# Cross-attention on one core: queries and keys stacked over partitions by DMA, one product per head, denominators inverted in a compact tile

## What was changed

Context comes in already transposed from the host (with the columns of Wq, Wk, bq, bk and the rows of Wo permuted there), two batches at a time. Queries and keys are projected in their natural layout, written high and low to DRAM, and read back as stacks: for a pair of heads, 96 partitions that hold query parts (hi, lo, hi) against key parts (hi, hi, lo), and two more rows for the maxima and their selector. So one product replaces two for each head's transposed scores, POOL's masking disappears, and the row maxima's score units have 2x240 columns in two products. Values and a one beside each of them make numerator and denominator in one product. ACT copies these out of PSUM; DMA gathers the denominators to 64x64, DVE inverts them at the head of the next step, DMA spreads them over the partitions again and moves the odd heads; POOL multiplies. The maxima rows go by DMA into the stack, issued first in SyncE's step. The pipeline has two more steps ahead and two more behind.

```diff
+            def maxima_stacked(b, r, par):
+                sp.wait_ge(m_ready, b + 1)
+                for e in range(2):
+                    sp.dma_start(q_stack[STACK + e:STACK + e + 1, r].bitcast(F32), m_row[e:HEADS:2, par].bitcast(F32)).then_inc(m_landed[par], 16)
+            def queries_saved(b, par):
+                sp.wait_ge(q_lo, b + 1)
+                sp.dma_start(q_dram[par].rearrange("l c p s -> p l c s"), q_nat[:].bitcast(F32)).then_inc(q_saved[par], 16)
+            def queries_stacked(r, par, nth):
+                sp.wait_ge(q_saved[par], 16 * nth + 16)
+                for block, part in enumerate((0, 1, 0)):
+                    sp.dma_start(q_stack[block * ROWS:(block + 1) * ROWS, r].bitcast(F32),
+                                 q_dram[par, part].rearrange("c (j x) s -> x (c j) s", x=ROWS)).then_inc(q_landed[par], 16)
+            def keys_stacked(pair, par):
+                sp.wait_ge(k_saved, 16 * pair + 16)
+                for block, part in enumerate((0, 0, 1)):
+                    rows = k_dram[par, part].rearrange("c (j x e) k -> e x (c j) k", e=2, j=4)
+                    for e in range(2):
+                        sp.dma_start(k_stack[block * ROWS + e:(block + 1) * ROWS:2, par, :, e].rearrange("x j b k -> x j (b k)").bitcast(F32),
+                                     rows[e]).then_inc(k_landed[par], 16)
+            def denominators(b, par):
+                sp.wait_ge(od_first, b + 1)
+                sp.wait_ge(od_second, b + 1)
+                sp.dma_start(den_c[:, par, :],
+                             od[1:P:ROWS, par].rearrange("j g c (q t) -> j (g c q) t", t=HALF)).then_inc(den_landed[par], 16)
+            def odd_heads_moved(par, nth):
+                sp.wait_ge(den_landed[par], 16 * nth + 16)
+                sp.dma_start(od[1:P:2, par, 0], od[0:P:2, par, 1]).then_inc(o_moved[par], 16)
+            def reciprocals_spread(b, par, nth):
+                sp.wait_ge(r_saved[par], 16 * nth + 16)
+                for g in range(2):
+                    sp.dma_start(r_rows[g:P:2, par].rearrange("p c s -> p (c s)"),
+                                 r_dram[par, :, g].unsqueeze(1).to_broadcast([4, DK, CH * SEQ])).then_inc(r_landed[par], 16)
...
+            def step(i, r, turn):    # SyncE
+                par, other = r % 2, 1 - r % 2
+                if exists(i, -1):
+                    maxima_stacked(i - 1, slot(r, -1), other)
+                if exists(i, -3):
+                    reciprocals_saved(i - 3, other)
+                    odd_heads_moved(other, halved(r, turn, -3))
+                if exists(i, 1) and r % 2 == 1:
+                    keys_saved(halved(r, turn, 1), ((r + 1) // 2) % 2)
+                if exists(i, -1) and exists(i, 3):
+                    sp.wait_ge(xres_ready, i)
+                    load_x(i + 3, slot(r, 3))
+                if r % 2 == 0 and exists(i, 4):
+                    sp.wait_ge(ct_lo, halved(r, turn, 2) + 1)
+                    load_ctx(i + 4)
+                if exists(i, -4):
+                    store(i - 4, r)
+                if exists(i, -3):
+                    reciprocals_spread(i - 3, other, halved(r, turn, -3))
+                if exists(i, 1):
+                    queries_saved(i + 1, other)
+                if exists(i, 1) and r % 2 == 1:
+                    keys_stacked(halved(r, turn, 1), ((r + 1) // 2) % 2)
+                if exists(i, -2):
+                    denominators(i - 2, par)
+                if exists(i, 1):
+                    queries_stacked(slot(r, 1), other, halved(r, turn, 1))
...
-                    pe.matmul(dst, kh_hi[:, par, c, h, j], q_ops[:, par, c, h, 0], start=True, stop=False)
-                    last = pe.matmul(dst, kh_lo[:, par, c, h, j], q_ops[:, par, c, h, 1], start=False, stop=True)
+                    last = pe.matmul(bank[B_ST[p % 2]][0:KEYS, e * SEQ:(e + 1) * SEQ], k_stack[:, r // 2, p, e, r % 2],
+                                     q_stack[:, r, p], start=True, stop=True)
...
+                for e in range(2):
+                    j = 2 * half_u + e
+                    last = pe.matmul(bank[B_S[u % 2]][:, e * 2 * KEYS:(e + 1) * 2 * KEYS].rearrange("p (e k) -> p e k", e=2),
+                                     q_stack[0:STACK, r, j, t * P:(t + 1) * P],
+                                     k_stack[0:STACK, slot_k, j, :, r % 2], start=True, stop=True)
...
+                for g in range(2):
+                    for j in range(4):
+                        last = pe.matmul(bank[B_O[c]][ROWS * j:ROWS * (j + 1), g * SEQ:(g + 1) * SEQ],
+                                         v_one[0:KEYS, r, c * HC + 2 * j + g].rearrange("k d o -> k (d o)"),
+                                         probs[0:KEYS, c, 2 * j + g], start=True, stop=True, tile_position=(0, ROWS * j))
...
+            def heads_kept(b, par, c, done):   # ACT
+                act.activation(od[:, par, :, c], bank[B_O[c]].rearrange("p (g s) -> p g s", g=2), ACT.Copy).then_inc(done, 1)
+            def max_rows(b, par, nth):         # ACT
+                act.activation(m_row[:, par], bank[B_MT][0:HEADS, 0:SEQ], ACT.Copy).then_inc(m_ready, 1)
+            def normalised_output(b, par, nth):   # POOL
+                pool.tensor_tensor(o_f[:], od[:, par, 0], r_rows[:, par], ALU.mult).then_inc(norm_done, 1)
-                dve.reciprocal(r_den[:, c], bank[B_O[c]][:, SEQ:2 * SEQ]).then_inc(rden_h, 1)
+                dve.reciprocal(rden_c[:, par, :], den_c[:, par, :]).then_inc(rden_b, 1)
```

More of the change, by code:

```diff
@@ L40 @@
 PAIRS = HEADS // 2
+ROWS = 32
+BLOCKS = 3
+STACK = BLOCKS * ROWS
 GT = 4
@@ L183, in build @@
         x_loaded = [sem(f"x_loaded{i}") for i in range(RING)]
-        ctx_loaded = [sem(f"ctx_loaded{i}") for i in range(RING)]
         x2_stored = [sem(f"x2_stored{i}") for i in range(RING)]
+        ctx_loaded, k_saved = sem("ctx_loaded"), sem("k_saved")
+        q_saved, q_landed, k_landed, m_landed, den_landed, o_moved, r_saved, r_landed = (
+            [sem(f"{n}{i}") for i in range(2)]
+            for n in ("q_saved", "q_landed", "k_landed", "m_landed", "den_landed", "o_moved", "r_saved", "r_landed"))
         x2b_loaded = [sem(f"x2b_loaded{i}") for i in range(2)]
@@ L212, in batches, with halved, turned @@
         def batches(eng, step):
-            for i in range(RING):
-                step(i, i, 0)
-            with eng.Fori(1, BATCH // RING - 1) as j:
+            for i in range(-2, 2 * RING):
+                step(i, i % RING, i // RING)
+            with eng.Fori(2, BATCH // RING - 1) as j:
                 for k in range(RING):
                     step(j * RING + k, k, j)
-            for i in range(BATCH - RING, BATCH + 3):
+            for i in range(BATCH - RING, BATCH + 5):
                 step(i, i % RING, i // RING)
-        def own(h):
-            return slice(h * HALF, (h + 1) * HALF)
+        def halved(r, turn, n):
+            return turn * 2 + (r + n) // 2
+        def turned(r, turn, n):
+            return turn + (r + n) // RING
         PAIR_OF_BANKS = (2, 4, 6, 4)
@@ L305, in _ @@
+            batches(sp, step)
             for r in range(RING):
@@ L401, in keys_low @@
[L401 to L408, removed]
@@ new lines, in step @@
+            def step(i, r, turn):
+                par, other = r % 2, 1 - r % 2
+                if exists(i, -1):
+                    residual_base(i - 1, slot(r, -1), turned(r, turn, -1))
+                if exists(i, 2):
+                    rstd(i + 2, par)
+                    first_normalised(i + 2, par, slot(r, 2))
+                if r % 2 == 0 and exists(i, 2):
+                    context_low(halved(r, turn, 2), ((r + 2) // 2) % 2)
+                if exists(i, -3):
+                    normalised_output(i - 3, other, halved(r, turn, -3))
+                    o_low(i - 3)
@@ L534, in q_high, with context_high @@
[L534 to L544 removed]
+            def context_high(pair, par):
+                act.wait_ge(ctx_loaded, 16 * pair + 16)
+                if later(pair, 2):
+                    act.wait_ge(v_done, pair * 2 - 2)
+                act.activation(ctxT_hi[:, par], ctx_t[:], ACT.Copy).then_inc(ct_hi, 1)
@@ new lines, in queries_high, with keys_high @@
+            def queries_high(b, before, nth):
+                act.wait_ge(q_done, b + 1)
+                if later(b, 1):
+                    act.wait_ge(q_saved[before], 16 * nth + 16)
+                for c in range(CH):
+                    last = act.activation(q_nat[:, 0, c], bank[B_Q][:, c * SEQ:(c + 1) * SEQ], ACT.Identity, bias=bq_c[:, c:c + 1])
+                last.then_inc(q_hi, 1)
+            def keys_high(pair):
+                act.wait_ge(k_done, pair + 1)
+                if later(pair, 1):
+                    act.wait_ge(k_saved, 16 * pair)
+                for c in range(CH):
+                    last = act.activation(k_nat[:, 0, c], bank[B_K][:, c * 2 * KEYS:(c + 1) * 2 * KEYS],
+                                          ACT.Identity, bias=bk_c[:, c:c + 1])
```

(158 more changed lines are left out.)

516 lines of the change are left out of this document (185 added, 331 removed).

## What the kernel has to compute

```python
# x [64, 256, 256], ctx [64, 120, 256], 16 heads of 16; all float32
q = split_heads(layernorm(x) @ Wq + bq)
k = split_heads(ctx @ Wk + bk)
v = split_heads(ctx @ Wv + bv)
P = softmax(einsum('bhqd,bhkd->bhqk', q, k) / 4, axis=-1)
O = einsum('bhqk,bhkd->bhqd', P, v)
x = x + tanh(g_xattn) * (merge_heads(O) @ Wo + bo)
x = x + tanh(g_ffn) * ffn_int8(layernorm(x))   # two quantised products, 256 -> 1024 -> 256
```

## Baseline

| | |
|---|---|
| time, median of 3 | 1604.09 us (1603.55 to 1607.41) |
| the profiled execution | 1605.06 us, span 1603.3 us |
| PE busy | 1438.6 us (90%), 12200 matmuls |
| DVE busy | 1377.4 us (86%) |
| ACT busy | 1157.5 us (72%) |
| POOL busy | 1026.4 us (64%) |
| DMA, hardware-dynamic queue | 95.19 MB, 18.6% of 16 engines' span |
| busy in 40 slices, PE | 4889999999999999999999999999838888899998 |
| busy in 40 slices, DVE | 4888888888888888888888888888849999788887 |
| granted clock in 40 slices, tenths | 9999999999999999999999999999969999999999 |

### Its profile

The page is one execution under the profiler, slowest core; times in us unless marked ns, Lnnn a source line. Parts: engine busy times, 40 slices in busy tenths (PEclk is TensorE's granted clock), DMA queues, the critical chain, the costliest instruction groups (busy, mean ns, idle before and its releaser), DMA issues.

```text
span 1603.3 us, 37460 instructions
## 1 busy us (share of the span) xinstructions
PE 1438.6 (90%) x12200; PEld 1036.9 (65%) x12200; DVE 1377.4 (86%) x2682; ACT 1157.5 (72%) x2168; POOL 1026.4 (64%) x1210
## 2 busy tenths in 40 slices
PE   4889999999999999999999999999838888899998
PEld 3667776776777677767776677677623444566665
DVE  4888888888888888888888888888849999788887
ACT  5777777777777777777777777777635665677876
POOL 6677777767676767676767776777538884233332
PEclk9999999999999999999999999999969999999999
DMA  4011110111001101110110111110023331155445
GB/s 126 29 34 34 40 41 32 32 42 39 32 32 42 39 32 32 48 32 32 32 48 32 32 37 44 32 32 24 21 72 119 105 105 66 53 158 156 144 145 158
DMA packets 99014, 95.68 MB, mean 60 GB/s; under 512 B 6816, under 2 KB 98720, under 8 KB 98976
## 3 DMA queue, kind: packets, MB, share of 16 engines
q1 hardware_dynamic: 98976, 95.19, 18.6%
HBM read 61.61 MB, written 33.55 MB: 59 GB/s over the span
## 4 chain that ended last, share of the span: by engine, by line
PE 48%; ACT 19%; issue 16%; DVE 14%; POOL 1%; DMA 1%; ACTq 0%; SPq 0%; POOLq 0%; DVEq 0%
ACT kT_hi L530 9%; PE psum L792 8%; PE psum L750 8%; PE psum L869 8%; ACT q_ops L538 7%; PE psum L898 6%; PE psum L778 6%; PE psum L779 5%; DVE acc_max L1132 4%; DVE kT_lo L962 3%; DVE m_neg L989 3%; ACT xn L569 2%; PE psum L668 2%; PE psum L670 2%; PE psum L669 2%
## 5 line engine op out<-in xcount | busy, mean ns | idle before, releaser
L551 ACT ACTIVATE probs<-psum 120x512 f32<-120x512 f32 x512 | 297.6, 595 | 190.6 <-PE psum L779 168.4
L396 POOL TENSOR_TENSOR kh_hi<-kT_hi,half_mask 128x480 fp32r<-128x480 f32 x256 | 244.9, 989 | 189.5 <-ACT kT_hi L530 189.5
L989 DVE TENSOR_REDUCE m_neg<-psum 128x4 f32<-128x480 f32 x512 | 321.3, 648 | 14.0 <-PE psum L750 3.5
L750 PE MATMUL psum<-kh_hi,q_ops 128*128 128x480 f32 x512 | 223.1, 437 | 85.2 <-DVE v_pair L971 76.6
L869 PE MATMUL psum<-xqT,w1q 128*128 (+1 forms) x1024 | 256.9, 385 | 26.5 <-DVE acc_max L1132 19.1
L778 PE MATMUL psum<-q_ops,kh_hi 128*120 128x256 f32 x1024 | 270.9, 290 | 1.6 <-DVE x_max L1018 1.4
L779 PE MATMUL psum<-q_ops,kh_lo 128*120 128x256 f32 x1024 | 261.8, 281 | 0.0
L404 POOL TENSOR_TENSOR kh_lo<-kT_lo,half_mask 64x480 fp32r<-64x480 f32 x256 | 246.7, 983 | 0.0
L1003 DVE RECIPROCAL r_den<-psum 128x256 f32<-128x256 f32 x128 | 223.9, 1750 | 1.0 <-PE psum L792 1.0
L750 PEld LDWEIGHTS psum<-kh_hi,q_ops 128*128 128x128 f32 x512 | 97.0, 189 | 189.1 <-POOL kh_hi L396 92.7
L656 ACT ACTIVATE h_i<-psum,hid_bias,hid_scale 128x512 int16<-128x512 f32 x256 | 178.3, 780 | 55.0 <-PE psum L869 45.4
(11 more groups left out here) (162 smaller groups left out, 3297.6 us busy)
## 6 DMA issues: line engine op xcount, KB each, us to landing
x_t<-x_dram SPq DMA_DIRECT2D x64, 512.0 KB, 4.1
x_t<-in_x SPq DMA_DIRECT2D x64, 256.0 KB, 2.8
x_dram<-xres SPq DMA_DIRECT2D x64, 256.0 KB, 2.1
out<-y_t SPq DMA_DIRECT2D x32, 512.0 KB, 3.2
ctx_t<-in_ctx SPq DMA_DIRECT2D x64, 120.0 KB, 2.5
w_raw<-in_L_ffn_w SPq DMA_DIRECT2D x2, 1024.0 KB, 10.2
w_raw<-in_L_xattn_Wk SPq DMA_DIRECT2D x1, 256.0 KB, 3.8
w_raw<-in_L_xattn_Wv SPq DMA_DIRECT2D x1, 256.0 KB, 4.1
```

The lines of the kernel that those rows point to most:

```text
L396: last = pool.tensor_tensor(kh_hi[:, par, c, h], kT_hi[:, c, h].bitcast(F32).unsqueeze(1).to_broadcast([P, HH, KEYS]), half_mask[:].unsque ...
L551: act.activation(probs[0:KEYS, c, hl:hl + 2], bank[B_ST[p % 2]][0:KEYS].rearrange("k (e s) -> k e s", e=2), ACT.Exp, scale=SCALE).then_inc ...
L750: pe.matmul(bank[B_S[u % 2]][:, 0:HH * KEYS], q_ops[:, par, c, h, 0, t * P:(t + 1) * P], kh_hi[:, par, c, h].rearrange("p h k -> p (h k)") ...
L989: dve.tensor_reduce(m_neg[:, par, t, h:h + 4], bank[B_S[u % 2]][:, 0:HH * KEYS].rearrange("p (h k) -> p h k", h=HH), AX.X, ALU.max, negate ...
```

## A guess before measuring

The prediction took a loop over the maxima in phase A to bound the kernel at 13.5 us a batch: 64 x 3.9 = 250 us less, about 10 us more for the longer pipeline, hence 1360 us (1280 to 1480).

## On the chip

Run time went up by 12.0%.

The changed kernel takes 1798.38 us (1797.12 to 1799.66) against 1604.39 us: a ratio of 1.1201, 95% interval 1.1185 to 1.1218. It is 194 us slower, where 244 us less were forecast. The feed-forward part is the same: its first product starts at 1200.8 us before and at 1392.6 us after, and 402.5 and 403.6 us are left from there. Nearly all of the loss is in phase A.

What follows compares the result with a forecast made beforehand.

Steps and rivals of the forecast that it cites:

- The work of each engine: Phase A, a batch: DVE 15.4 to near 10.5 us, ACT near 10.5, TensorE near 11; no engine over 11 us.
- the terms listed for it: DVE: reciprocals two of 1.75 us to one of 0.5, two 0.48 us query subtractions, 0.7 us key subtractions, 0.8 us products less.
- The reciprocal of 64x64: On DVE, one of 0.5 us, estimated by columns, replaces two of 1.75 us.
- The bytes: DMA in phase A: 2.9 MB a batch instead of 0.63.
- SyncE's issues: SyncE issues about 17 transfers of 0.4 us, near 7 us a batch, between waits that stand in a row.
- The first step that failed: DMA in phase A: 2.9 MB a batch at 311 GB/s, priced at 9.7 us.
- The second step that failed: Phase A's maxima: transposed, copied, moved by DMA in 3 us, eight score and exponential pairs about 10 us; 13.5 us a batch.
- The third step that failed: TensorE in phase A: about 106 instructions a batch at some 107 ns, near 11 us; no clock change counted.
- The rival that was named: Stacks' transfers into 16 or 32 partitions take twice the packets' time: 19 us DMA a batch, near 1700 us; slower 0.11.

## Afterwards

### Why the prediction was wrong

The prediction said 1360 us (1280 to 1480), faster. The kernel took 1798 us, against 1604 us before. Of the 438 us between forecast and result, a change to one transfer took back 140 us, changes of order 114 us more, and 185 us stay open.

**What held.** The work of each engine shrank about as forecast: DVE from 15.4 to 9.8 us a batch (10.5 forecast, though the terms listed for it leave 9.9), ACT from 13.1 to 8.6 (10.5 forecast), TensorE from about 154 to 105 instructions (106 forecast). The reciprocal of 64x64 took 0.54 us (0.5 forecast) in place of two of 1.75 us. The bytes were 3.0 MB a batch (2.9 forecast). SyncE's issues, forecast near 7 us a batch at 0.4 us each, had medians between 0.39 and 0.68 us by kind, which add up to some 9 us a batch. TensorE's busy time did not follow its instructions; that is the third step below.

**The first step that failed: the price of the transfers, by bytes over all engines.** It divided 2.9 MB by 311 GB/s and wrote 9.7 us (the division gives 9.3); the whole queue took 11.4 us a batch, still well under the step. But one transfer among them didn't run on all engines. Each of the two transfers of the reciprocals' spread reads four rows, each sixteen times over, into 64 partitions. In a stretch of 2 us with the spread in flight and only the end of the queries' save behind it, the DMA engines' share was 0.26, and 98 to 100 GB/s moved: about four of sixteen. From its issue to its use by POOL the spread took 6.5 to 7.4 us (steps between 500 and 640 us). The queries' save, issued behind it, landed in 6.7 us (median). With the spread cut by blocks of 32 partitions, so that its source begins with a dimension of 16, it took 4.2 to 4.4 us from issue to use, the queries' save landed in 3.4 us, and the kernel took 1658.8 us: with the same bytes, 140 of the 194 us of loss were gone. This is the main cause of the slowdown: a spread on about four of the sixteen DMA engines, in a chain of hand-overs that closes the step.

The Trainium skill says how many engines a transfer gets, in "DMA: Bandwidth & Descriptors", section "Why a DMA increments its semaphore by 16 and not by 1": the largest number up to 16 that divides the slowest dimension (other than one) of both sides. For 64 and 4 that is four, and the share of 0.26 agrees. The same page's "Queues, rings and completion order" has each engine consume its descriptors in the order of its ring; the queries' save, slow behind the spread and quick without it, agrees. The edit also made four transfers of two, into blocks of partitions where they had gone into every second one, so neither was held constant. But the share of 0.26 was seen with nothing changed, and in the same kernel a single transfer of 128 KB into every second partition, the odd heads' move, landed in 2.1 us. Both point to the engines. Which four they are is in no trace here.

**The second step that failed: the loop that closes the step.** The prediction had a loop over the maxima: transposition, copy, 3 us of DMA, eight exponentials, 13.5 us. The measured loop is another one, and 20.25 us long. From the maxima's transposition it goes over the output product and the next queries on TensorE (3.8 to 4.7 us until ACT copies the queries), the queries' parts on ACT and DVE, then in every second step the layer statistics and the store that waits for them, and in the others the context's high part on ACT, its low part on POOL and the next context load, which waits for that. Behind these SyncE issues the reciprocals' spread. Then come its landing, POOL's product, ACT's copy of the heads, the inputs' high part, DVE's low part, and the eighth maximum. Apart from the spread none of these is long; each stands in some engine's order ahead of what the step waits for. With the cut spread also issued ahead of the context load and the store, the kernel took 1621.8 us. With DVE's low part also behind the last maximum and ACT's high part of the output one exponential earlier, 1545.1 us, 0.962 of the kernel before (0.955 to 0.968). Moving the low part while ACT's copy of the heads and the high part of the output went to the end gained nothing (1798.9 us, and 1791.8 us with the cut spread): the output product then waited up to 4.3 us. So the order matters nearly as much as the transfer (114 us from 1658.8 to 1545.1, against 140), and in that other order the cut spread gave only 7 us. No run moved DVE's low part alone, so how the last 77 us divide between the two moves is not shown.

**The third step that failed, a term put at nothing: TensorE's clock.** The prediction took 106 instructions at the 107 ns of the kernel before, near 11 us, and concluded that no engine needs more. TensorE was busy 15.2 us a batch (300.25 us over 19.75 batches). Times the mean clock of 0.77 that is 11.7 us, an estimate of the same work at the full clock: the count was right, the clock was missing. Before, it was granted 1.00 from 400 to 800 us; over the stretch of after from 400 to 800 us the mean was 0.77. Behind a wait of 4.0 us with no matmul the output product of twelve matmuls ran at 0.50 (1.2 GHz instead of 2.4) and took 2.5 us. With 24 idle products put into that wait the mean clock was 0.90 and the kernel 47 us faster. So the lower clock follows in part from the wait and adds to it. It is about a quarter of the loss by this run; it overlaps with the 140 us, since a shorter wait also keeps the clock.

**The rival that was named** ended on the right side for another reason: it had the stacks' transfers into 16 or 32 partitions take twice the packets' time, 19 us a batch, and gave 1700 us. The queue took 11.4 us. In the changed kernel TensorE's score units never waited for a stack from 400 to 800 us. The queries' stack binds only once the rest is mended: in the kernel of 1545 us, with the spread cut and earlier and the two parts moved, the first score unit waits for the queries' stack, 40.6 us in 400.

**What stays open.** From 1545 to the forecast 1360 us there are 185 us, 2.9 us a batch. The wait for the queries' stack is 1.7 us a batch of it (40.6 us over 24 batches). TensorE is still busy 13.8 us a batch there, at a mean clock of 0.87, which alone is over the forecast step of 13.5 us. The rest was not taken apart, and a kernel with fewer bytes in the stacks was not tried.

### What to carry to other kernels

Price a transfer by the engines that it will get before its bytes: look at the first dimension of both sides, and expect a broadcast whose source has four rows to be slow and to hold up what is queued behind it (here a share of 0.26, and 6.7 us instead of 3.4 for the save behind it). When each engine gets less work but the step gets more hand-overs, the sum of busy times doesn't give the step; write down the order on every engine, walk one whole step through it, the DMA queue's issuer included, and find what stands ahead of the last thing that the next step needs. Then move all that stands ahead of it together: a reordering that frees one wait can lengthen another by the same amount.

### What the runs showed of the hardware

- Two transfers of 128 KB, each from four broadcast rows, with the end of a save behind them, ran at a share of 0.26 of the 16 DMA engines and about 100 GB/s over 2 us, and took 6.5 to 7.4 us from issue to use; four parts of 64 KB with a source that begins with sixteen landed in 2.3 us each and took 4.2 to 4.4 us together.
- The granted clock fell to 0.50 not only behind a wait of 4 us. In this stretch of after it is at 0.50 too, though TensorE's idle time in the 3.7 us ahead was 1.1 us in all:

```profile
604.00:607.70 3.70, 2.62 (x15) 2.17 (x16) 3.66 (x8) 1.95 (x4) 0.74 (x1) 0.97 0.45 129
607.70:608.40 0.70, 0.70 (x4) 0.56 (x3) 0.27 (x1) 0.34 (x2) 0.00 (x0) 0.50 0.28 75
608.50:610.30 1.80, 1.80 (x17) 0.57 (x16) 0.66 (x1) 0.27 (x1) 0.00 (x0) 0.50 0.73 236
```

- An issue by SyncE took 0.4 us for the loads of the inputs and the store, 0.6 us for each of the two transfers of the spread (1.22 us for both) and 0.7 us for each row of maxima (1.43 us for two): the change has near 17 issues a batch.
